# Projections inside the self-attention slots: order on the tensor engine and choice of evacuating engine

## What was changed

In slots 0 and 3 to 7 the tensor engine now does the first fill ahead of the scores of the slot, where it did it behind them. In slots 3 to 7 the first fill is copied out by the vector engine (it was the scalar engine) and the second by the scalar engine (it was the vector engine). Fill 0 stays with the vector engine and fill 1 with the scalar engine; fill 2 goes from the vector engine to the scalar engine. In the vector engine's slot the copy now stands ahead of the maximum of the scores, where it stood behind the scaling of the probabilities. In the scalar engine's slot it now stands behind the copy of the heads' output, where it stood ahead of it.

```diff
+        EVAC_V = (0, 3, 5, 7, 9, 11)
...
         def evac_of(i):
 
-            g = len(FIRST) + i
-            return "evac_v" if g % 2 else "evac_a", g // 2 + 1
+            mine = [j for j in range(FILLS) if j <= i and (j in EVAC_V) == (i in EVAC_V or i < 0)]
+            if i in EVAC_V or i < 0:
+                return "evac_v", len(FIRST) // 2 + len(mine)
+            return "evac_a", (len(FIRST) + 1) // 2 + len(mine)
...
-                evac_slots(act, copy, "evac_a", c, b, nxt)
                 kv = () if nxt else kv_of(c)
                 if kv:
                     kv_evac(act, copy, 0, kv[0])
                 if prev or c >= 2:
                     heads_out(P - 2, c - 2)
+                evac_slots(act, copy, "evac_a", c, b, nxt)
...
                 if prev or c >= 2:
                     turned(P - 2, c)
+                evac_slots(V, copy, "evac_v", c, b, nxt)
                 if nxt or c + 1 < PAIRS:
                     top(P + 1, c + 1)
...
                     norm_probs(P, c)
                 if c == 2 and prev:
                     residual(b - 1, b, FILL_BANK, 0)
-                evac_slots(V, copy, "evac_v", c, b, nxt)
...
-                after_scores, after_values = ((c, None), (None, c), (None, c))[c] if c < len(LATE) else \
+                before_scores, after_values = ((c, None), (None, c), (None, c))[c] if c < len(LATE) else \
                     SLOTS.get(c, (None, None)) if nxt else (None, None)
                 kv = () if nxt else kv_of(c)
+                if before_scores is not None:
+                    fill_slot(before_scores, b)
                 if nxt or c + 1 < PAIRS:
                     scores(P + 1, c + 1)
-                if after_scores is not None:
-                    fill_slot(after_scores, b)
```

## The computation

```python
def _attn(xq, xc, Wq, Wk, Wv, Wo, bo):
    q = (xq @ Wq).reshape(B, N, HEADS, D_HEAD)
    k = (xc @ Wk).reshape(B, S, HEADS, D_HEAD)
    v = (xc @ Wv).reshape(B, S, HEADS, D_HEAD)
    scores = jnp.einsum('bnhd,bshd->bhns', q, k) * scale
    attn = jax.nn.softmax(scores, axis=-1)
    out = jnp.einsum('bhns,bshd->bnhd', attn, v).reshape(B, N, HEADS * D_HEAD)
    return out @ Wo + bo
...
x = _attn(_ln(x, g1, b1), _ln(x, g1, b1), Wq1, Wk1, Wv1, Wo1, bo1) + x
```

## Baseline

| what | value |
|---|---|
| median of 3 runs | 923.88 us (923.53 to 924.08) |
| profiled execution, its own time | 927.71 us |
| its span in the profile | 925.9 us |
| TensorE busy, whole span | 791.5 us (85%) |
| VectorE, ScalarE, GpSimd busy | 754.2, 641.0, 584.3 us |
| stretch 660 to 860 us: TensorE busy | 191.83 of 200 us, granted clock 1.00 |
| same stretch: VectorE, ScalarE busy | 147.06, 119.61 us |

### Its profile

One profiled execution on the slowest core, in us unless ns is written; L12 is line 12 of the kernel. 1 busy time (PEld: TensorE's weight loads), 2 busy tenths in 40 slices (PEclk: granted clock), 3 DMA queues, 4 the chain that ended last, 5 costly groups with the idle time before them and its releaser, 6 DMA issues.

```text
span 925.9 us, 10960 instructions
## 1 busy us (share of the span) xinstructions
PE 791.5 (85%) x3184; PEld 520.2 (56%) x3184; DVE 754.2 (81%) x1111; ACT 641.0 (69%) x1408; POOL 584.3 (63%) x306
## 2 busy tenths in 40 slices
PE   8588888888888888978887877677999998979978
PEld 6255555555554555545555555455666665569843
DVE  1499998988999989999899999984887776757623
ACT  4697888777878778787887787663666675634423
POOL 2199999999999999999998888983000000014300
PEclk9589999998998999999989898789999999999979
DMA  3578274253452633435425335200000000000000
GB/s 113 229 273 285 72 251 140 90 172 129 163 173 95 228 115 120 172 102 187 150 80 202 121 141 180 95 0 1 1 1 1 0 1 1 1 0 1 0 1 23
DMA packets 16093, 95.11 MB, mean 103 GB/s; under 512 B 3204, under 2 KB 5608, under 8 KB 7848
## 3 DMA queue, kind: packets, MB, share of 16 engines
q1 hardware_dynamic: 16040, 94.49, 29.5%
HBM read 93.30 MB, written 1.18 MB: 102 GB/s over the span
## 4 chain that ended last, share of the span: by engine, by line
PE 44%; DVE 25%; issue 11%; ACT 5%; POOL 1%; DVEq 0%; POOLq 0%; ACTq 0%
PE psum L1524 10%; DVE hs L1234 8%; DVE psum L1252 5%; PE psum L1475 4%; DVE hs L1242 4%; PE psum L723 3%; PE psum L300 3%; PE psum L694 3%; PE psum L716 3%; PE psum L705 3%; PE psum L1490 2%; PE psum L1506 2%; PE psum L294 2%; PE psum L809 2%; PE psum L867 2%
## 5 line engine op out<-in xcount | busy, mean ns | idle before, releaser
L1419 POOL TENSOR_TENSOR hc<-hs,bc 128x1280 f32<-128x1280 f32 (+1 forms) x128 | 354.6, 2770 | 42.5 <-issue 23.0
L1524 PE MATMUL psum<-hc,ident 128*128 128x320 f32 (+1 forms) x1024 | 305.2, 451 | 12.7 <-POOL hc L1419 12.7
L1524 PEld LDWEIGHTS psum<-hc,ident 128*128 128x128 f32 x1024 | 206.9, 206 | 108.9 <-issue 28.6
L1242 DVE TENSOR_TENSOR_SCAN hs<-psum,drive 128x320 f32<-128x320 f32 x256 | 207.0, 809 | 13.7 <-ACT psum L965 11.1
L1407 POOL TENSOR_TENSOR drive<-uu,bc 128x640 f32<-128x640 f32 x128 | 198.4, 1550 | 17.9 <-DVE uu L1290 17.9
L1234 DVE TENSOR_TENSOR_SCAN hs<-drive,psum 128x640 f32<-128x640 f32 x128 | 188.1, 1470 | 0.1
L965 ACT ACTIVATE psum<-dt,nega 128x320 f32<-128x320 f32 x256 | 134.7, 526 | 74.2 <-DVE hs L1242 74.1
L1475 PE MATMUL psum<-hn,wtap 128*128 128x320 f32 x256 | 95.0, 526 | 38.9 <-DVE xi L1268 37.4
L975 ACT ACTIVATE drive<-dt,nega 128x319 f32<-128x319 f32 x256 | 127.7, 546 | 0.0
L408 POOL COPY dt<-hs 128x256 f32<-128x256 f32 (+1 forms) x8 | 3.1, 398 | 182.6 <-DVE hc L377 170.1
L1252 DVE TENSOR_TENSOR psum<-psum,bc 128x640 f32<-128x640 f32 x128 | 103.3, 807 | 0.1
(11 more groups left out here) (153 smaller groups left out, 1156.5 us busy)
## 6 DMA issues: line engine op xcount, KB each, us to landing
bc<-x_scratch SPq DMA_DIRECT2D x64, 1280.0 KB, 6.4
wtap<-w_taps SPq DMA_DIRECT2D x4, 512.0 KB, 6.8
win<-w_in SPq DMA_DIRECT2D x4, 256.0 KB, 5.9
wq<-w_q SPq DMA_DIRECT2D x2, 512.0 KB, 8.7
x_scratch<-xd SPq DMA_DIRECT2D x16, 40.0 KB, 1.5
wout<-w_out SPq DMA_DIRECT2D x4, 128.0 KB, 6.0
wk<-w_k SPq DMA_DIRECT2D x1, 512.0 KB, 8.2
wv<-w_v SPq DMA_DIRECT2D x1, 512.0 KB, 9.0
```

Of the source, the lines that this page charges most:

```text
L1242: V.tensor_tensor_scan(hs[:, 1, idx % OUTS, :], bank(DA1_BANK), dbu1[:, s % NBUF, :], 0.0, ALU.mult, ALU.add).then_inc(S["scan1_done"], 1)
L1419: pool.tensor_tensor(hc[:, :, slot_of(T, p), lo:], hs[:, :, slot_of(T, p), lo:], c_s, ALU.mult)\
L1524: i = mm(bank(Y_BANK + hf, lo), ident[:, :], hc[:, hf, slot_of(T, p).start + k, lo:], start=False, stop=p == SPAIRS - 1 and k == PAIR - 1)
```

## Forecast, written ahead of the run

The tensor engine was taken as the limit in self-attention, with no stall in the 15 ordinary slots; removed waits of 1.1 + 0.3 = 1.4 us took 923.9 to 922.5 us, range 921.2 to 924.6 us.

## On the chip

About level: a run takes 0.43% less time than it did.

The changed kernel takes 920.34 us (median of 11 runs, 916.09 to 925.15), the kernel before in the same sessions 924.33 us (11 runs, 922.97 to 925.93). The ratio is 0.9957, with a 95% interval of 0.9939 to 0.9976: 4.0 us faster, between 2.2 and 5.6 us.

A forecast was written before the change was run, and what follows sets the result against it.

The forecast's parts named there:

- The change removes no tensor work, so in those slots it can only add or leave things as they are: Ordinary self-attention slots: tensor engine groups stand end to end with no wait between them, so no gain was expected there.
- The copy of the second fill, done 0.16 us before it is needed, gives no stall in the 15 slots: Ordinary slots: the scalar engine's copy ends 1.77 us after its fill began, the next first fill starts at 1.93 us.
- 1.1 us kept of the 1.76 us that the layer norm's mean waited in the last batch: Last batch: the mean's wait for fill 0's copy goes, but fill 1 hangs on the scalar engine's chain; 1.1 us kept.
- 0.3 us kept at the start, of the 0.86 us that fill 1 of the first batch waited: First batch: fill 1's wait goes, but the values behind it hang on the vector engine's copy; about 0.3 us kept.
- The strongest way to the other side: 15 first fills: scalar copy 0.36 us later stalls each by 0.2 us, kernel 925.5 us; chance of slower 0.13.

## Looking back

### Why the prediction was wrong

The main cause of the gain is in the tensor engine's order and lies in two places. In slots 3 to 7 of the first three batches (15 slots, twelve of them with two projections, called fills), putting the first fill right behind the transposes of the probabilities (the turn) shortened a slot with two fills from 5.07 to 4.96 us (5.04 us in two of the twelve): 1.54 us in all. Around slot 0, where fill 0 is now done and copied early, the waits for that copy went: slot 0 of the last batch became 2.03 us shorter and the start 0.58 us, while slots 1 of the later batches became 1.43 us longer together. With smaller parts this makes 3.53 us in the stretch of self-attention (173.70 to 170.17 us), and the timed runs gave 4.0 us (2.2 to 5.6), where 1.4 us were forecast.

**"The change removes no tensor work, so in those slots it can only add or leave things as they are": this step, on the ordinary slots, failed.** The slots were read rightly as back to back, but back to back was taken for a floor: the term of the 15 slots was put at nothing and was 1.54 us, and another 0.38 us of the same kind came in slot 0 of the second and third batch. Without these two about 1.6 us would remain; that this is near the forecast 1.4 us is partly luck, as the misses below cancel. The same groups in another order take less. These are a slot with two fills of the second batch before and after, from the tensor engine's timeline (start, length, line, operation): turn, scores, fill, values, fill, turn before; turn, fill, scores, values, fill, turn after.

```profile
701.17 1.04 PE L705 MATMUL psum<-ident,bc 128*128 128x128 f32 x8
702.14 1.13 PE L694 MATMUL psum<-bc 64*128 64x256 f32 x8
703.20 1.13 PE L300 MATMUL psum<-xi,wq 128*128 x4
704.26 1.08 PE L716 MATMUL psum<-bc 128*64 128x256 f32 x8
705.28 1.13 PE L300 MATMUL psum<-xi,wk 128*128 x4
706.24 1.04 PE L705 MATMUL psum<-ident,bc 128*128 128x128 f32 x8
```

```profile
700.30 1.04 PE L708 MATMUL psum<-ident,bc 128*128 128x128 f32 x8
701.18 1.11 PE L301 MATMUL psum<-xi,wq 128*128 x4
702.22 1.13 PE L697 MATMUL psum<-bc 64*128 64x256 f32 x8
703.28 1.08 PE L719 MATMUL psum<-bc 128*64 128x256 f32 x8
704.29 1.13 PE L301 MATMUL psum<-xi,wk 128*128 x4
705.26 1.04 PE L708 MATMUL psum<-ident,bc 128*128 128x128 f32 x8
```

The shapes tell what changed: each matmul of turns and fills uses the whole array (128*128), each of the scores half its rows (64*128), each of the values half its columns (128*64). Before, the slot went whole, scores, whole, values, whole: four changes. After, the fill stands next to the turn, and there are three. From turn to the group behind it takes 0.97 us before (701.17 to 702.14) and 0.88 us after (700.30 to 701.18); the other steps are alike to 0.02 us. The weight loads of the kernel before show the difference between two neighbours:

```profile
700.96 1.01 PEld L705 LDWEIGHTS psum<-ident,bc 128*128 128x128 f32 x8
702.14 0.73 PEld L694 LDWEIGHTS psum<-bc 64*128 64x128 f32 x8 [0.17 <-issue]
```

From fill to turn the shape stays, and the load begins 0.21 us ahead of the turn's matmuls (701.17). From turn to scores it changes, and the load begins only with them (702.14). In slot 0 of the second and third batch, where no copy holds the fill, the same move saved 0.19 us (4.16 to 3.97); the next step says what the copy takes of this in the other slots.

Three runs show that the order does this and not slot 0 or the copies. With slot 0 alone changed, the slot with two fills stayed at 5.07 us; with everything but slot 0 changed, it took 4.96 us. And with the second fill moved between scores and values in three slots of each batch, which brings the fourth change of shape back at no wait, those slots took 0.07 to 0.09 us more than after the change, although the fills behind them became 0.08 us shorter. The new copies with the old order were not run; against them as the cause speaks that, before, no group in these slots shows a wait. The Trainium skill states the rule, in "TensorEngine Tiling (Array Packing)", section "Key Properties": a change of the tiling mode, and not merely of the tile, drains the tensor engine. This case agrees with it in direction, at about 0.15 to 0.19 us for a change. That the drain is what takes this time no trace here shows by itself; the runs show that the neighbours in the order do.

**The copy of the second fill, done 0.16 us before it is needed, gives no stall in the 15 slots: held only against the old start.** The copy ended 1.77 us behind the start of its fill, as forecast, and no first fill starts later than the scores did. But the first fill could start 0.09 us earlier than that, and there the copy is what it waits for. The copy ends at 661.04, the first fill's weights are loaded from 661.09, 0.02 us ahead of its matmuls, and it takes 1.11 us. Where the copy was done early, as behind slot 7, the load starts 0.11 us ahead and the fill takes 1.03 us:

```profile
679.91 0.73 PEld L301 LDWEIGHTS psum<-xi,wk 128*128 128x128 f32 x4
680.02 1.03 PE L301 MATMUL psum<-xi,wk 128*128 x4
```

All 15 first fills took 1.11 to 1.13 us, so the copies still cost 0.08 us in each, about 1.2 us in all (an estimate), and no idle time shows it. This accounts for a gain of 0.11 us in a slot with two fills where slot 0 gained 0.19 us. That the cost was not larger hangs on the copies having been handed over as well: with the tensor engine's new order and the old copies, 13 of the 15 fills waited, for up to 0.48 us, the slot took 5.6 us and the kernel 934.67 us.

**1.1 us kept of the 1.76 us that the layer norm's mean waited in the last batch: right in mechanism, too small.** The mean no longer waits, and fill 1 behind it does hang on the scalar engine's chain: its wait went from 0.23 to 0.66 us. Slot 0 became 2.03 us shorter (the wait and one change of shape) and slot 1 0.53 us longer, 1.5 us kept. A further 0.42 us came in slot 3, where a fill for the next stage waits 0.35 us for the vector engine and waited 0.78 us: the copy of fill 2 had gone to the scalar engine. With slot 0 alone changed, and that copy where it was, the wait stayed at 0.78 us.

**0.3 us kept at the start, of the 0.86 us that fill 1 of the first batch waited: measured 0.58 us.** The values behind it wait 0.57 us where they waited 0.22 us, as was feared, but the groups ahead of them come earlier by more.

**What no step had: new waits in slot 1.** Fill 0 ahead of the scores makes the maximum and the scaling of the probabilities later in a slot that is only 3.97 us long, so the vector engine comes late to the copy of the turned probabilities, and the values of slot 1 wait 0.41 us. Slot 1 took 4.54 us where it took 4.09 us, in two batches: 0.90 us lost. With slot 0 put back as it was, it took 4.18 and 4.20 us.

The strongest way to the other side, a scalar copy that comes 0.36 us later and stalls each first fill by 0.2 us, did not happen: the copy came as early as before.

What stays open is the timed sum beyond the 3.53 us; these lie inside its interval of 2.2 to 5.6 us. The kernel before, traced twice, spent 173.70 and 173.66 us in the stretch but had spans of 925.9 and 920.2 us, so single times say little at this size. With slot 0 alone changed the timed gain was 2.1 to 8.0 us, where the trace has 1.57 us. Part of it may be the clock: with slot 0 as before, the 1.76 us gap ahead of the mean was once followed by a granted clock of 0.50 that cost 1.32 us, and three times it was not.

### What to carry to other kernels

A tensor engine that shows no idle time need not be at its floor while its groups use the array in different shapes: count the changes between whole, half-row and half-column groups in a loop, and put groups of one shape side by side. Here one change less was worth 0.19 us, and 0.11 us where a copy still held the next group. Such a move also shifts which copy is needed next, so the copy must move to an engine that is free at that moment; here the order without the copies cost 10 us. A copy that only just arrives can hold the load of weights without any idle time in the timeline, so compare the start of the load with the end of the copy. And look at the shortest slot: work put ahead there delays the vector engine's chain, and the next slot pays.

### What the runs showed of the hardware

Between groups of matmuls of one shape the next load of weights began 0.11 us (turn to fill) or 0.21 us (fill to turn) ahead of its matmuls where no copy held it; between whole, half-row and half-column groups it began only with them, and each such change cost about 0.15 to 0.19 us that the timeline of the matmuls shows as busy time.

A gap of 1.76 us on the tensor engine was followed once in four times by a granted clock of 0.50; behind gaps of 2.37 and 3.56 us (one each) it fell too, and behind 1.53 and 1.54 us it stayed at 1.00. A removed wait of this length can thus be worth more in some executions than its own time, by 1.3 us here.
